# Attention's output through DRAM with columns on partitions, divided two units later and projected without turning

## What was changed

The output of a half of a unit is copied to `o_sb` as before, and now stored to DRAM as it is, with its rows of denominators. When a unit's two halves are stored, a job loads 128 columns of output (two units' heads, 512 positions) into `attn` and the denominators of the same places into `den`, in sixteen transfers together. VectorE takes the reciprocal of `den` and multiplies, one job per unit behind the unit's maxima, two units later; the last two jobs stand among the tiles. The turns in the units, the gathering, the turning back and its copy are gone, and the projection takes `attn` as its stationary operand directly. The places of two bank uses leave the plan, so `NUSE` is 40 and not 42, and the first three units of VectorE and SyncE stand outside their loops. The load of the first expert waits for the last product with v instead of the last division.

```diff
-              "A..B.W.", "AB....W.", "A.B..WW", "A...B", "A..B.", "AWW.B"]
+              "A..B.W.", "AB....W.", "A.B..WW", "A..B", "A.B.", "AWW.B"]
-PLACES = {4: ("mt", 1), 27: ("mt", 0), 37: ("ot", 1), 38: ("ot", 0)}
+PLACES = {4: ("mt", 1), 27: ("mt", 0)}
...
+JOBS = UNITS
+NEEDS = {0: QT, QT: JOBS - 1, QT + 4: JOBS}
...
+        o_parts = nc.dram_tensor("o_parts", [2 * UNITS, G, 32, CH], F32, kind="Internal").ap()
...
+        den = sb("den", [P, 2, CH], F32)
...
# SyncE
+            def store_out_rows(n, half):
+                sp.wait_ge(o_kept, n * 2 + half + 1 + 2)
+                sp.sem_inc(alone, 1)
+                at = sp.value_load(store_at[0:1, bass.ds(n, 1)], min_val=0, max_val=2 * UNITS - 3)
+                sp.dma_start(o_parts[bass.ds(at + 2 * half, 1)].rearrange("u g c t -> (u g c) t"), o_sb[:, half]
+                             ).then_inc(o_stored[half], 16)
+            def load_job(n, i, room=0):
+                for half in range(2):
+                    sp.wait_ge(o_stored[half], min(n, UNITS) * 16 + 16 if isinstance(n, int) else n * 16 + 16)
+                if room == 0:
+                    sp.wait_ge(job_done, n - 1)
+                sp.sem_inc(alone, 1)
+                at = sp.value_load(job_at[0:1, bass.ds(i, 1)], min_val=0, max_val=(UNITS - 1) * CH)
+                for j in range(2):
+                    rows = o_parts[bass.ds(i * 2 + j, 1)]
+                    for g in range(G):
+                        p = (j * G + g) * DH
+                        src = rows[:, g].rearrange("u c t -> (u c) t")
+                        sp.dma_start(attn[p:p + DH, bass.ds(at, CH)], src[0:DH]).then_inc(job_loaded, 16)
+                        sp.dma_start(den[p:p + DH, room], src[DH:2 * DH]).then_inc(job_loaded, 16)
-            def unit(n, r, load):
+            def unit(n, r, load, after, job):
                 base = NPRO + n * NUSE
+                if after:
+                    store_out_rows(n - 1, 1)
                 max_rows(n, r, 1, base + MT_AT[1])
                 if load:
                     sp.wait_ge(pv_done, n * NSTEP + NPROB)
                     load_unit(n + 2, (r + 2) % RING)
+                if job:
+                    load_job(n, n - 2)
+                store_out_rows(n, 0)
                 max_rows(n + 1, (r + 1) % RING, 0, base + MT_AT[0])
...
# VectorE
-                    else:
-                        half = use[1]
...
-                        nc.vector.reciprocal(rden[:, half, :], o_t[:, :, DH]).then_inc(dve_own, 1)
...
-                        nc.vector.tensor_tensor(attn[:, bass.ds(slot, 256)].rearrange("p (q c) -> p q c", c=DH),
-                                                o_t[:, :, 0:DH], rden[:, half, :].unsqueeze(2).to_broadcast([P, 16, DH]),
-                                                ALU.mult).then_inc(sm_free, 1)
+            def job(i, room=0):
+                at = dve.value_load(job_at[0:1, bass.ds(i, 1)], min_val=0, max_val=(UNITS - 1) * CH)
+                dve.wait_ge(job_loaded, i * (4 * G * 16) + 4 * G * 16)
+                rows = attn[:, bass.ds(at, CH)]
+                nc.vector.reciprocal(den[:, room], den[:, room]).then_inc(den_turned, 1)
+                dve.wait_ge(den_turned, i + 1)
+                nc.vector.tensor_tensor(rows, rows, den[:, room], ALU.mult).then_inc(job_done, 1)
...
+                    use_banks(n, SEQ, NPRO + n * NUSE, NPRO + k * NUSE)
+                    job(n - 2)
+            use_banks(UNITS - 1, SEQ_LAST, NPRO + (UNITS - 1) * NUSE, NPRO)
+            job(UNITS - 3)
...
                 route_tile(t, t % 2)
+                if t in (1, 2):
+                    job(UNITS - 3 + t, t - 1)
...
# TensorE
-                    for q in range(4):
-                        ins = nc.tensor.transpose(sm[:, par, q * P:(q + 1) * P], o_sb[:, half, q * P:(q + 1) * P], ident[:, :])
...
             def project(t, par):
-                pe.wait_ge(trA_kept, t + 1)
+                if t in NEEDS:
+                    pe.wait_ge(job_done, NEEDS[t] + 1)
                 pe.wait_ge(z_done, t + 1)
+                c, q = t // 4, t % 4 * P
                 for k in range(KC):
                     for a in range(2):
-                        ins = nc.tensor.matmul(st[:, 2 - 2 * par + a, 0:WH], a_T[:, par, k], wo_sb[:, k, a],
+                        ins = nc.tensor.matmul(st[:, 2 - 2 * par + a, 0:WH], attn[:, (c * KC + k) * CH + q:(c * KC + k) * CH + q + P], wo_sb[:, k, a],
...
             def tile(t, par):
-                if t + 2 < NT:
-                    turn_attn(t + 2, par)
                 project(t + 1, 1 - par)
```

More of the change, by code:

```diff
@@ L144 @@
 PLAN = body_plan(PLAN_STEPS, SEQ, True)
-SEQ_LAST = [("mt", 1), ("ot", 1), ("ot", 0)]
-PLAN_LAST = body_plan(["A.BW", "A.BW", "ABW", "ABW", "ABW", "ABW", "ABW."] + ["ABW"] * 5, SEQ_LAST, False)
+SEQ_LAST = [("mt", 1)]
+PLAN_LAST = body_plan(["A.BW"] + ["ABW"] * 11, SEQ_LAST, False)
 PRO = bank_uses(MX, {len(MAXUSES[0]) + 3: ("mt", 0)})
 NUSE, NPRO = len(SEQ), len(PRO)
-assert NUSE % SMB == 0
-OT_AT = [SEQ.index(("ot", half)) for half in range(2)]
+JOBS = UNITS
+NEEDS = {0: QT, QT: JOBS - 1, QT + 4: JOBS}
 MT_AT = [SEQ.index(("mt", half)) for half in range(2)]
 MX_END = [SEQ.index(("mx", half, len(MAXUSES[half]) - 1)) for half in range(2)]
-LAST_OT = SEQ_LAST.index(("ot", 1))
 LAST_MT = SEQ_LAST.index(("mt", 1))
@@ L229, in got_use, with first_bank @@
     return t + k - 1 if t < TWICE else 2 * t - TWICE + k
-def bank(k):
-    return (NPRO + k) % SMB
+def first_bank(r):
+    return (NPRO + r * NUSE) % SMB
 def layer(nc, xT, x, wq, wk, wv, wo, woT, wg, bg, we, be, cos, sin, kcos, ksin, out):
@@ L251, in layer @@
         routed = nc.dram_tensor("routed", [E * REG, D], F32, kind="Internal").ap()
+        o_parts = nc.dram_tensor("o_parts", [2 * UNITS, G, 32, CH], F32, kind="Internal").ap()
         experts_out = nc.dram_tensor("experts_out", [TILES * P, D], F32, kind="Internal").ap()
-        attn = sb("attn", [P, (UNITS + 1) * CH + P * 4], F32)
+        attn = sb("attn", [P, UNITS * CH + 1024], F32)
         x_ch = attn[:, 0:NCHUNK * KC * CH].rearrange("p (b k t) -> p b k t", b=NCHUNK, k=KC)
@@ L285, in layer @@
         o_sb = sb("o_sb", [P, 2, CH], F32)
-        rden = sb("rden", [P, 2, 16], F32)
+        den = sb("den", [P, 2, CH], F32)
+        job_at = sb("job_at", [1, JOBS], I32)
+        store_at = sb("store_at", [1, UNITS], I32)
         pmax = sb("pmax", [P, 16, 2], F32)
@@ L304, in layer @@
         a_tok = sb("a_tok", [P, 2, D], F32)
-        a_T = sb("a_T", [P, 2, KC, P], F32)
         x_res = sb("x_res", [P, 2, D], F32)
@@ L357, in layer @@
         sm = ctx.enter_context(nc.psum_tensor("sm", [P, SMB, CH], F32))
-        turn_bank = [st[:, 0], ot[:, :]]
         turned_bank = [ot[:, :], st[:, 1]]
@@ L396, in layer @@
         alone = sem("alone")
-        dve_own = sem("dve_own")
-        attn_done = sem("attn_done")
         w3_loaded = sem("w3_loaded")
         we_loaded = sem("we_loaded")
-        a_ready = sem("a_ready")
-        trA_ready = sem("trA_ready")
-        trA_kept = sem("trA_kept")
+        o_stored = [sem(f"o_stored{h}") for h in range(2)]
+        job_loaded = sem("job_loaded")
+        job_done = sem("job_done")
+        den_turned = sem("den_turned")
         woT_loaded = sem("woT_loaded")
@@ L452, in _ @@
                 sp.sem_inc(mrow_set[p], 16)
+                sp.sem_inc(o_stored[p], 16)
             def load_chunk(c):
@@ L540, in unit @@
                     load_unit(n + 2, (r + 2) % RING)
+                if job:
+                    load_job(n, n - 2)
+                store_out_rows(n, 0)
                 max_rows(n + 1, (r + 1) % RING, 0, base + MT_AT[0])
-            with sp.Fori(0, 4) as i:
+            for n in range(RING):
+                unit(n, n, True, n > 0, n > 1)
+            with sp.Fori(1, 4) as i:
                 for k in range(RING):
[L545 to L548, removed]
+                    unit(i * RING + k, k, True, True, True)
+            unit(12, 0, True, True, True)
+            unit(13, 1, True, True, True)
+            unit(14, 2, False, True, True)
+            store_out_rows(UNITS - 2, 1)
             max_rows(UNITS - 1, 0, 1, NPRO + (UNITS - 1) * NUSE + LAST_MT)
+            load_job(UNITS - 1, UNITS - 3)
+            store_out_rows(UNITS - 1, 0)
             def load_resid(t, par, first=False):
@@ L557, in _ @@
                 load_resid(par, par, first=True)
-            sp.wait_ge(attn_done, 1)
+            store_out_rows(UNITS - 1, 1)
+            load_job(UNITS, UNITS - 2)
+            load_job(UNITS + 1, UNITS - 1, 1)
+            sp.wait_ge(pv_done, UNITS * NSTEP + NPROB)
             def load_expert(e):
@@ L576, in _ @@
                 load_pair(i)
-            sp.wait_ge(a_ready, QT)
+            sp.wait_ge(y_ready, QT)
             load_biases(0)
@@ L599, in _ @@
             sp.wait_ge(tab_ready, 1)
-            sp.wait_ge(a_ready, NT)
+            sp.wait_ge(y_ready, QT + 4)
             sp.wait_ge(sent[0], 32 * QT)
@@ L652, in _ @@
```

(71 more changed lines are left out.)

## The computation

```python
# x: (2, 1024, 512); 32 query heads, 8 key/value heads of 16; 8 experts, top 2
q = rope((x @ Wq) by heads); k = rope((x @ Wk) by heads); v = (x @ Wv) by heads
scores = einsum('bkgqd,bkmd->bkgqm', qg, k) / sqrt(16), causal
out = einsum('bkgqm,bkmd->bkgqd', softmax(scores), v)     # (b, heads, s, 16) -> (b, s, 512)
x = layernorm(x + out @ Wo)
logits = x @ W_gate + b_gate; top 2 of 8 experts per row
y = mean over the two of relu(x @ W_e[e] + b_e[e])
x = layernorm(x + y)
```

## Baseline

| | before |
|---|---|
| median of 3 runs | 841.54 us (838.53 to 842.97) |
| the profiled execution's own time | 840.17 us, span 838.4 us |
| TensorE busy | 789.4 us (94%) |
| VectorE busy | 584.9 us (70%) |
| ScalarE busy | 424.3 us (51%) |
| mean granted clock of TensorE | 0.972 of full speed |
| chain that ended last | TensorE 79%, VectorE 9%, issue 4%, DMA 3% |

### One profiled run, no edit

How to read it: one execution, slowest core, us unless ns; L and a number is a source line. 1 busy time by engine, 2 the same in 40 slices (tenths; PEclk the granted TensorE clock), 3 DMA queues, 4 the chain that set the end, 5 groups by cost and what they waited for, 6 DMA issues and landing times.

```text
span 838.4 us, 16979 instructions
## 1 busy us (share of the span) xinstructions
PE 789.4 (94%) x4706; PEld 385.3 (46%) x4738; DVE 584.9 (70%) x1198; ACT 424.3 (51%) x650; POOL 233.1 (28%) x432
## 2 busy tenths in 40 slices
PE   6999989999999999999999999988999889999990
PEld 2545634344344434444443444433887444444440
DVE  3659868888888888888888888840578562112666
ACT  0322246665676667567666657765554323233231
POOL 3334221222123122212312221221165500006363
PEclk9999969999999999999999999997999899999996
DMA  9755221220331133022202302001689674548987
GB/s 330 250 126 125 94 65 28 56 56 2 54 54 36 19 54 54 5 50 54 47 8 54 54 16 39 1 27 32 195 301 368 237 273 131 146 128 234 283 229 205
DMA packets 54455, 94.76 MB, mean 113 GB/s; under 512 B 9168, under 2 KB 21968, under 8 KB 54416
## 3 DMA queue, kind: packets, MB, share of 16 engines
q1 hardware_dynamic: 42720, 67.28, 30.2%
q0 software_dynamic: 6080, 16.78, 7.2%
q10 hardware_dynamic: 5616, 10.23, 3.2%
HBM read 59.00 MB, written 32.77 MB: 109 GB/s over the span
## 4 chain that ended last, share of the span: by engine, by line
PE 79%; DVE 9%; issue 4%; DMA 3%; DVEq 2%; ACT 1%; SPq 0%; POOL 0%; POOLq 0%; ACTq 0%
PE ot L1412 17%; PE sm L1373 16%; PE st L1396 16%; PE st L1521 11%; PE st L1327 5%; PE st L1476 4%; PE sm L1371 3%; PE sm L1384 2%; DVEq L1248 2%; PE ot L1327 1%; DVE stat L1067 1%; DVE early L1278 1%; DMA x_res<-x 1%; DVE early L1251 1%; DVE pmax L1010 1%
## 5 line engine op out<-in xcount | busy, mean ns | idle before, releaser
L1010 DVE TENSOR_REDUCE pmax<-sm 128x1 f32<-128x512 f32 (+3 forms) x432 | 268.5, 666 | 55.8 <-PE sm L1373 55.4
L842 ACT ACTIVATE arena<-st 128x1024 f32<-128x1024 f32 (+2 forms) x288 | 240.1, 881 | 90.4 <-PE st L1396 85.3
L1373 PE MATMUL sm<-k_ring,arena 96*128 96x512 bf16 (+3 forms) x768 | 207.7, 330 | 2.0 <-issue 0.3
L1396 PE MATMUL st<-arena,k_ring 99*128 99x512 bf16 (+3 forms) x768 | 186.1, 331 | 3.7 <-ACT arena L842 3.4
L1521 PE MATMUL st<-arena,early 128*128 x312 | 143.8, 604 | 5.3 <-ACT early L902 4.5
L1412 PE MATMUL ot<-arena,v_ring 128*32 128x512 f32 (+2 forms) x1152 | 128.5, 538 | 1.7 <-ACT o_sb L834 1.7
L708 POOL TENSOR_SCALAR_AFFINE_SELECT arena<-arena 128x512 f32<-128x512 f32 x96 | 60.5, 638 | 235.1 <-ACT arena L842 235.0
L1008 DVE TENSOR_REDUCE nmax<-sm 128x1 f32<-128x384 f32 (+3 forms) x176 | 101.7, 635 | 8.1 <-PE sm L1373 5.2
L1373 PEld LDWEIGHTS sm<-k_ring,arena 96*128 96x128 bf16 x768 | 72.9, 98 | 74.8 <-DVE pmax L1010 29.9
L1396 PEld LDWEIGHTS st<-arena,k_ring 99*128 99x128 bf16 x768 | 64.3, 98 | 70.3 <-issue 26.9
L842 ACT ACTIVATE early<-st 128x256 f32<-128x256 f32 (+1 forms) x96 | 55.8, 605 | 71.9 <-PE st L1396 71.9
(11 more groups left out here) (182 smaller groups left out, 699.1 us busy)
## 6 DMA issues: line engine op xcount, KB each, us to landing
attn<-routed SPq DMA_DIRECT2D x39, 256.0 KB, 3.2
experts_out<-early ACTq DMA_DIRECT2D x39, 256.0 KB, 3.4
arena<-we SPq DMA_DIRECT2D x8, 1024.0 KB, 8.0
arena<-q_parts SPq DMA_DIRECT2D x16, 384.0 KB, 4.4
attn<-xT SPq DMA_DIRECT2D x4, 1024.0 KB, 9.4
arena<-q_parts SPq DMA_DIRECT2D x16, 256.0 KB, 4.3
x_res<-x SPq DMA_DIRECT2D x16, 256.0 KB, 4.5
q_parts<-early SPq DMA_DIRECT2D x24, 128.0 KB, 2.2
```

The lines of the kernel that those rows point to most:

```text
L842: nc.scalar.activation(probs_at[s % NPROB][:, 2 * hp:2 * hp + 2, 0:w], st[:, 2 * hp:2 * hp + 2, 0:w], ACT.Exp, scale=SCALE).then_inc(exp_d ...
L1010: return nc.vector.tensor_reduce(dst, src, AX.X, ALU.max)
L1373: ins = nc.tensor.matmul(sm[:, par, col:col + w], q_ring[0:ROWS, r, q_col(h, qt * P):q_col(h, qt * P) + P], k_ring[0:ROWS, r, k0:k0 + w], ...
L1396: ins = nc.tensor.matmul(st[:, h, 0:CH - c0], k_ring[0:MROW + 3, r, kb * P:(kb + 1) * P], q_ring[0:MROW + 3, r, q_col(h, half * CH) + c0:q ...
```

## Measured

The kernel now needs 11.7% more time.

The changed kernel took 940.01 us in the median (938.97 to 941.88) beside 842.25 us of the kernel before: a ratio of 1.117, with a 95% interval of 1.114 to 1.121. That is 98 us slower, where 868 us was forecast with a range up to 882.

A forecast was written before the change was run, and what follows sets the result against it. TensorE was taken to set the pace in the attention units, busy 29.88 of 30.00 us. From 841.5 us, minus 13 (turns), minus 3 (end), plus 44 (bank waits) was given as 869; predicted 868 us, range 852 to 882.

The forecast's parts named there:

- The reciprocal's price: In VectorE's job per unit: a reciprocal of 128x512 takes an estimated 3.3 us, about 6.1 ns an element.
- The wait: Between two units' maxima: TensorE waits 3.4 us per unit for a bank; thirteen jobs in full units lose 44 us.
- VectorE's chain from the last maximum to the freed bank: Between units: pending reduce, job and one more reduce take 5.8 us before VectorE frees the bank TensorE needs.
- TensorE's work that it can do meanwhile: After a unit's last maximum: three banks and three score pairs of 0.43 us keep TensorE working an estimated 2.4 us.
- The removed turns: On TensorE's chain in the units: two groups of four turns, 0.44 us each, gone; 13 us gained over 15 units.
- The end: The 16 tiles after the units: each loses four turns, partly offset by waits and two division jobs; 3 us gained.
- DMA has room: In the units: the DRAM trip, 1 MB a unit, two units ahead of its use, fits in DMA's spare capacity.
- The strongest way to the other side: In VectorE's job: long-row reciprocal costs only 0.7 us, job about 1.5 us fits the banks' slack; about 827 us.

## Looking back

### Why the prediction was wrong

The direction and the place were forecast: the reciprocal of 128x512 stands in one block between the maxima of two units, VectorE frees no bank meanwhile, and TensorE waits. The size was not: 868 us were forecast with 852 to 882 as the range, and 940 were measured. (The forecast's terms, 841.5 - 13 - 3 + 44, add up to 869.5; it gave 869 for them and then predicted 868.) For the units 44 - 13 = 31 us of loss were forecast and 76.5 measured; for the tiles behind them 3 us of gain were forecast and 20.5 us of loss measured.

**The main cause.** VectorE's division job of 4.1 us in one piece makes TensorE wait 4.55 us at the start of 12 units, and TensorE then works at half clock for a while. A unit takes 35.16 us and not 29.13, and the last product with v comes 76.5 us later. With the reciprocal alone left out, and every transfer in place, the kernel took 866.2 us instead of 940.0; with the same divisions done in four pieces spread over the unit it took 869.0 us, with a bank wait of 0.2 us at a time. So neither the trip through DRAM nor VectorE's share of work explains what the units lost.

**The reciprocal's price held.** It was put at 3.3 us, by a line through 157 ns for one element and 248 ns for 16; it is 3.353 us. The Trainium skill, "VectorE: DVE Perf Modes", section "First, the fixed hardware budget", says that the reciprocal is an iterated divide with a repeat count of 8. The traces agree that it is much longer than a plain pass: 128x128 takes 0.94 us and 128x512 3.353 us, so 6.3 ns for each further element, where the plain product needs 0.69 us for 512. That is 4.8 times as long for 512, and no run shows how the repeat count turns into this time.

**The wait was mis-sized: 3.4 us forecast, 4.55 measured.** VectorE's chain from the last maximum to the freed bank was put at 5.8 us and is 6.35: the register load with the last small reduce takes 0.9 us and not 0.3. TensorE's work that it can do meanwhile was put at 2.4 us; it is 1.9 us, from 451.34 to 453.20 us of the span. Both errors point the same way, and they weigh much because a wait is the small difference of two longer times.

**A missing term: the clock.** Nothing was put down for what follows a wait. Behind 4.55 us of standing still the granted clock is 0.50 for over 3 us, behind some of these waits for about 6. In the kernel with all jobs left out a unit takes 28.82 us; with the wait it would be 33.37, and it is 35.16, so 1.8 us a unit are put down to the clock. Wait and clock together are 6.3 us instead of 3.4 in the four units measured, and 6.5 us by the mean of eleven units (35.3 us). Twelve times that is 76 to 78 us, where 44 us were forecast for 13 units; the thirteenth job stood ahead of the last unit and made that one 3 us longer. With the reciprocal taken of half the columns, every wait was 3.2 us: a unit in which the clock fell behind it lasted 33.4 us, one in which it stayed at 1.00 lasted 32.2 us, and the clock's part was 1.1 us on average. With the reciprocal left out the wait was 1.17 us and the clock stayed at 1.00.

**The removed turns: 0.88 us a unit forecast, 0.31 us measured**, in the kernel with all jobs left out (28.82 against 29.13 us). These are TensorE's two groups of four transposes of the kept output. Their rows on the chain of waits were read as if all of their time would go. But behind the turns stood a score pair that needs ScalarE's exp; without the turns it waits 0.21 us for it, and its lead over the kernel before shrinks from 0.76 to 0.38 us. Over 15 units the turns are worth 5 us, not 13.

**The end: 3 us of gain forecast, 20.5 us lost.** The prediction priced the transfers of a job by their bytes ("DMA has room") and not by their number. The last two jobs are 32 transfers, which SyncE issues one after the other in 17 us, ahead of the expert weights and of x for the third tile; VectorE waited 19.2 us for that x, of which 10 us passed before the last of these issues; the rest is mostly the transfer of x itself, 7.8 us, issued behind two experts' weights. In the kernel with the divisions in four pieces, moving these issues between those of the first tiles, and VectorE's last two jobs to later tiles with them, took the kernel from 869.0 to 857.3 us and VectorE's waits for x from 19.4 to 5.8 us. The two reciprocals among the tiles cost 5.7 us. Without any jobs the tiles take 64.6 us, 5.3 us less than the 69.9 of the kernel before, so the jobs cost 25.8 us there; some 8 to 10 us of that are in neither of the two parts, and their cause stays open. The forecast did put a cost on the two division jobs among the tiles, but only within its net gain of 3 us, without a figure.

**"DMA has room" was true of bandwidth alone.** While the 32 transfers were issued, the DMA engines were busy 0.27 of the time. In the units, the same 16 issues per job cost no more than 0.1 us: with the reciprocal left out a unit is 30.08 us, and 28.82 us with the 1.17 us of bank wait are 29.99. The Trainium skill, "Trainium Kernel Development and Optimization", section "Key Constraints", says that transfers issued from several engines' queues run on the same 16 DMA engines, so that a second queue saves only the issuing time. In these traces the issuing time mattered at the end, 10 of the 19.2 us that VectorE waited; a second queue was not tried there.

**The strongest way to the other side**, a cheap reciprocal with 827 us, did not occur. The kernel without jobs, at 831.3 us, shows about what the change could give if the division and the way back cost nothing.

### What to carry to other kernels

When work moves to an engine that paces another through a few buffers, price the longest block that it makes there, not its busy share. Subtract from the block what the waiting engine can do meanwhile, taken from its rows to a tenth of a microsecond, and add the time at half clock that follows a wait of some microseconds; split into pieces, the same work here cost under 1 us a unit instead of 6.

Price transfers by their number on the issuing queue too, above all where the queue also serves the next stage: half a microsecond each was more than what their bytes needed (a DMA share of 0.27). And an operation on the chain that is removed gives back only the time until the next engine behind it is late; look for it in the trace before you count the whole row.

### What the runs showed of the hardware

- A reciprocal on VectorE costs 6.3 ns per further element of a partition (128x128 0.94 us, 128x256 1.753 us, 128x512 3.353 us); a product of two tensors of 128x512 0.69 us.
- TensorE's granted clock stayed at 1.00 through waits of 1.17 us in every unit. With waits of 3.2 us it averaged 0.95 to 0.96, with 4.55 us 0.93 over four units. Behind the wait that ended at 458 us the stretch at half clock was over 3 us, behind the one that ended at 386 us about 6 us. The 4.55 us of wait thereby cost 6.3.
- The same wait does not always bring the clock down: with waits of 3.20 us each, it fell behind the one that ended at 409 us (0.57 over the next 4 us) and stayed at 1.00 behind the one at 442 us, and a unit with the fall was 1.3 us longer.
- A transfer with a computed address keeps SyncE busy for about half a microsecond: 32 of 32 KB each took 16.6 us to issue, though in the median they landed 1.7 to 1.8 us after their issue.
